# The last, 48-wide hidden tile of a feed-forward block: gate and up columns in one stationary operand

**Profiler page.** One profiled execution on the slowest core, in us unless ns is written; L12 is line 12 of the kernel. 1 busy time (PEld: TensorE's weight loads), 2 busy tenths in 40 slices (PEclk: granted clock), 3 DMA queues, 4 the chain that ended last, 5 costly groups with the idle time before them and its releaser, 6 DMA issues.

```text
span 1971.2 us, 31040 instructions
## 1 busy us (share of the span) xinstructions
PE 1804.0 (92%) x9958; PEld 1346.9 (68%) x9960; DVE 1038.4 (53%) x2462; ACT 652.8 (33%) x1349; POOL 1050.9 (53%) x1057
## 2 busy tenths in 40 slices
PE   6798998999989999999999898888898869999995
PEld 3455555655568888889888787777787845555553
DVE  6587456333234555445455565566565635555554
ACT  5620222222224444444444343334343322222220
POOL 0003777777777777720004644445444157777666
PEclk9898999999989999999999999999999979999998
DMA  6804334563668889875557877777777653333333
GB/s 207 257 10 144 136 127 167 186 231 140 241 219 282 280 282 283 276 215 174 170 176 221 262 237 227 235 233 233 221 233 223 187 156 113 107 109 100 101 96 104
DMA packets 261671, 374.55 MB, mean 190 GB/s; under 512 B 30357, under 2 KB 227081, under 8 KB 260617
## 3 DMA queue, kind: packets, MB, share of 16 engines
q1 hardware_dynamic: 211448, 227.51, 37.5%
q0 software_dynamic: 49920, 145.03, 22.3%
q10 hardware_dynamic: 144, 0.03, 0.0%
HBM read 189.47 MB, written 182.98 MB: 189 GB/s over the span
## 4 chain that ended last, share of the span: by engine, by line
PE 66%; DMA 15%; DVE 12%; issue 3%; SPq 2%; ACT 1%; DVEq 1%; POOL 1%; POOLq 0%; ACTq 0%
PE ps L1155 21%; DMA arena<-sorted_rows 14%; PE ps L1239 14%; PE ps L1172 11%; PE ps L1253 9%; PE ps L1228 5%; DVE arena L1026 2%; DVE xe L940 2%; PE ps L1141 1%; PE ps L1112 1%; PE ps L1079 1%; PE ps L1128 1%; SPq L437 1%; DVE xe L941 1%; DMA big<-in_x 1%
## 5 line engine op out<-in xcount | busy, mean ns | idle before, releaser
L511 POOL DMA_INDIRECT xe<-results,slots x512 | 528.2, 1032 | 580.2 <-DMA results<-arena 252.1
L1239 PE MATMUL ps<-arena 128*128 128x128 f32 x4608 | 589.4, 281 | 41.9 <-DVE arena L1009 40.5
L1239 PEld LDWEIGHTS ps<-arena 128*128 128x128 f32 x4608 | 539.9, 193 | 111.1 <-ACT arena L634 60.6
L1155 PE MATMUL ps<-arena,w 128*128 128x512 f32 (+1 forms) x768 | 345.8, 593 | 0.0
L500 POOL DMA_INDIRECT sorted_rows<-big,slots x256 | 258.4, 1010 | 83.8 <-issue 77.7
L1253 PE MATMUL ps<-big,arena 128*128 x1152 | 297.7, 381 | 0.3 <-DVE arena L1017 0.3
L500 POOL DMA_INDIRECT sorted_rows<-xe,slots x256 | 252.9, 988 | 78.0 <-issue 78.0
L925 DVE TENSOR_TENSOR arena<-arena,ps 128x512 f32<-128x512 f32 (+1 forms) x128 | 87.8, 686 | 356.0 <-ACT arena L602 355.0
L602 ACT ACTIVATE arena<-ps 128x512 f32<-128x512 f32 (+1 forms) x128 | 76.3, 596 | 574.3 <-PE ps L1155 573.4
L1009 DVE COPY arena<-big 128x512 f32 x576 | 230.2, 441 | 64.4 <-issue 64.1
L639 ACT ACTIVATE arena<-ps 128x256 f32<-128x256 f32 x288 | 110.4, 383 | 423.2 <-PE ps L1239 423.2
(11 more groups left out here) (156 smaller groups left out, 1162.0 us busy)
## 6 DMA issues: line engine op xcount, KB each, us to landing
arena<-sorted_rows SPq DMA_DIRECT2D x288, 288.0 KB, 3.8
results<-arena SPq DMA_DIRECT2D x288, 256.0 KB, 2.6
big<-in_x SPq DMA_DIRECT2D x32, 512.0 KB, 4.3
sorted_rows<-big SPq DMA_DIRECT2D x2, 4608.0 KB, 23.9
xe<-results,slots POOLq DMA_INDIRECT x512, 3.2
out<-xe SPq DMA_DIRECT2D x64, 128.0 KB, 2.0
sorted_rows<-big SPq DMA_DIRECT2D x48, 144.0 KB, 1.8
big<-in_wexp SPq DMA_DIRECT2D x1, 5632.0 KB, 18.6
```

The lines of the kernel that those rows point to most:

```text
L511: pool.indirect_dma_start(out=gathered_at[i % RING][:, k, :], out_offset=None, in_=results[half], in_offset=bass.IndirectOffsetOnAxis(ap=s ...
L1155: last = mm(ps[0:m, 2 + 2 * (s % 2) + u, :], w[:, u, c, lo:lo + m], src[:, c, :], start=c == 0, stop=c == DC - 1)
L1239: last = mm(ps[:, 2 + n % 2, (2 * s + u) * P:(2 * s + u + 1) * P], wgu[n % 2][:, s, at_w:at_w + INNER], rT[n % 2][:, (2 * s + c) * P:(2 * ...
```

**Starting point.**

| | us |
|---|---|
| median of 3 runs (lowest, highest) | 1974.25 (1972.17, 1979.03) |
| the profiled execution | 1973.12 |
| its span, first to last instruction | 1971.2 |
| PE busy | 1804.0 (92%) |
| DVE, ACT, POOL busy | 1038.4, 652.8, 1050.9 |
| mean granted clock of PE | 0.971 of 2.4 GHz |

**Task.**

```python
# branch 1: state-space layer and a gated FFN
u = rmsnorm(xn, ssm_w);  h_t = lam * h_(t-1) + B u_t;  x1 = xn + (C h + D u)
z = rmsnorm(x1, ffn_w)
gate = silu(z @ w1.T);  val = z @ w3.T          # w1, w3: 688 x 256
branch1 = x1 + (gate * val) @ w2.T              # w2: 256 x 688
# branch 2: mixture of experts, 32 experts of width 128, 8 per token, and a shared expert of width 256
routed = sum over the 8 experts chosen of weight * (silu(x We_gate) * (x We_up)) We_down
branch2 = routed + (silu(xn @ sh_gate.T) * (xn @ sh_up.T)) @ sh_down.T
```

**Patch.** The gate columns of the 48-wide tile become columns 0 to 47 of one stationary operand `w13_last`, the up columns its columns 64 to 111; columns 48 to 63 are set to zero. Two matmuls then write gate to partitions 0 to 47 and up to partitions 64 to 111 of one bank. ACT writes silu of the gate to partitions 64 to 111 of `gate`, DVE multiplies there, and the last 48 rows of w2 are loaded to partitions 64 to 111, so that the down product of s = 7 contracts over those. `w13` keeps 640 columns. The constants take 16 loads in place of 13, and the fold of the norm weight 6 instructions in place of 4.

```diff
-        w13 = sb("w13", [P, 2, DC, D_FF])
+        w13 = sb("w13", [P, 2, DC, FULL])                    # FULL = 640, REST = 48, UP_AT = 64
+        w13_last = sb("w13_last", [P, DC, UP_AT + REST])
...
-        def f_rows(s):
-            return P if s < CH - 1 else D_FF - (FT - 1) * P
+        def hidden_rows(s):
+            return slice(0, P) if s < CH - 1 else slice(UP_AT, UP_AT + REST)
...
-                             (shgu[:, :, :, :], shguT), (w13[:, :, :, :], w13T),
+                             (shgu[:, :, :, :], shguT), (w13[:, 0, :, :], w13T[:, 0, :, 0:FULL]),
+                             (w13[:, 1, :, :], w13T[:, 1, :, 0:FULL]),
+                             (w13_last[:, :, 0:REST], w13T[:, 0, :, FULL:]),
+                             (w13_last[:, :, UP_AT:], w13T[:, 1, :, FULL:]),
...
-                             (w2[0:D_FF - (FT - 1) * P, FT - 1, :], w2T[(FT - 1) * P:, :]),
+                             (w2[UP_AT:UP_AT + REST, FT - 1, :], w2T[FULL:, :]),
...
+            nc.gpsimd.memset(w13_last[:, :, REST:UP_AT], 0.0)
...
-                nc.scalar.activation(gate[s % 2][0:m, :], ps[0:m, 2 + 2 * (s % 2), :], ACT.Silu
+                nc.scalar.activation(gate[s % 2][hidden_rows(s), :], ps[0:m, 2 + 2 * (s % 2), :], ACT.Silu
...
+                up = 3 + 2 * (s % 2) if s < CH - 1 else 2 + 2 * (s % 2)
-                tt(h[c % HR][0:m, :], gate[s % 2][0:m, :], ps[0:m, 3 + 2 * (s % 2), :], ALU.mult).then_inc(h_made, 1)
+                tt(h[c % HR][at_p, :], gate[s % 2][at_p, :], ps[at_p, up, :], ALU.mult).then_inc(h_made, 1)
...
+                last = tsc(w13_last[:, c, :], w13_last[:, c, :], ffnw_col[:, c:c + 1], None, ALU.mult)
...
+                if s == CH - 1:
                     for c in range(DC):
-                        last = mm(ps[0:m, 2 + 2 * (s % 2) + u, :], w[:, u, c, lo:lo + m], src[:, c, :],
+                        last = mm(ps[0:UP_AT + REST, 2 + 2 * (s % 2), :], w13_last[:, c, :], zT[:, c, :],
                                   start=c == 0, stop=c == DC - 1)
...
-                w = shd[:, s, :] if s < 2 else w2[0:m, s - 2, :]
+                w = shd[:, s, :] if s < 2 else w2[at_p, s - 2, :]
...
-                    last = mm(ps[:, 6 + t // 2, (t % 2) * D:(t % 2 + 1) * D], h[c % HR][0:m, t * P:(t + 1) * P], w,
+                    last = mm(ps[:, 6 + t // 2, (t % 2) * D:(t % 2 + 1) * D], h[c % HR][at_p, t * P:(t + 1) * P], w,
```

More of the change, by code:

```diff
@@ L65, in build @@
     CH = FT + SHARED // P
-    HALF = CH // 2
+    FULL = (FT - 1) * P
+    REST = D_FF - FULL
+    UP_AT = 64
     FIRST = 9
@@ L282, in build @@
         block = ctx.enter_context(nc.Block())
-        CONSTS = 13
+        CONSTS = 16
         WEXP_LOADS = 1 + 1 + 4
-        def f_rows(s):
-            return P if s < CH - 1 else D_FF - (FT - 1) * P
+        def hidden_rows(s):
+            return slice(0, P) if s < CH - 1 else slice(UP_AT, UP_AT + REST)
         def group_rows(t, g):
@@ L348, in _ @@
                              (cT[:, :], CT), (ffnw_col[:, :], ffn_w_col),
-                             (shgu[:, :, :, :], shguT), (w13[:, :, :, :], w13T),
-                             (w2[:, 0:FT - 1, :], w2T[0:(FT - 1) * P, :].rearrange("(f p) d -> p f d", p=P)),
-                             (w2[0:D_FF - (FT - 1) * P, FT - 1, :], w2T[(FT - 1) * P:, :]),
+                             (shgu[:, :, :, :], shguT), (w13[:, 0, :, :], w13T[:, 0, :, 0:FULL]),
+                             (w13[:, 1, :, :], w13T[:, 1, :, 0:FULL]),
+                             (w13_last[:, :, 0:REST], w13T[:, 0, :, FULL:]),
+                             (w13_last[:, :, UP_AT:], w13T[:, 1, :, FULL:]),
+                             (w2[:, 0:FT - 1, :], w2T[0:FULL, :].rearrange("(f p) d -> p f d", p=P)),
+                             (w2[UP_AT:UP_AT + REST, FT - 1, :], w2T[FULL:, :]),
                              (shd[:, :, :], shdT)):
@@ L600, in gate_tile @@
                     act.wait_ge(h_made, c - 1)
-                m = f_rows(s)
-                nc.scalar.activation(gate[s % 2][0:m, :], ps[0:m, 2 + 2 * (s % 2), :], ACT.Silu
+                m = P if s < CH - 1 else REST
+                nc.scalar.activation(gate[s % 2][hidden_rows(s), :], ps[0:m, 2 + 2 * (s % 2), :], ACT.Silu
                                      ).then_inc(gate_ready, 1)
@@ L920, in h_tile @@
                 c = CH * g + s
-                m = f_rows(s)
+                at_p = hidden_rows(s)
+                up = 3 + 2 * (s % 2) if s < CH - 1 else 2 + 2 * (s % 2)
                 dve.wait_ge(gate_ready, c + 1)
@@ L974, in _ @@
             dve.wait_ge(consts_loaded, 16 * CONSTS)
+            dve.wait_ge(consts_made, 1)
             for c in range(DC):
@@ L987, in _ @@
                 for m in range(2):
-                    last = tsc(w13[:, m, c, :], w13[:, m, c, :], ffnw_col[:, c:c + 1], None, ALU.mult)
+                    tsc(w13[:, m, c, :], w13[:, m, c, :], ffnw_col[:, c:c + 1], None, ALU.mult)
+                last = tsc(w13_last[:, c, :], w13_last[:, c, :], ffnw_col[:, c:c + 1], None, ALU.mult)
             last.then_inc(w13_folded, 1)
@@ L1148, in gu_product @@
                     pe.wait_ge(h_made, c0 - 1)
[L1149 to L1153, removed]
+                if s == CH - 1:
                     for c in range(DC):
-                        last = mm(ps[0:m, 2 + 2 * (s % 2) + u, :], w[:, u, c, lo:lo + m], src[:, c, :],
+                        last = mm(ps[0:UP_AT + REST, 2 + 2 * (s % 2), :], w13_last[:, c, :], zT[:, c, :],
                                   start=c == 0, stop=c == DC - 1)
+                else:
+                    src = xT if s < 2 else zT
+                    w = shgu if s < 2 else w13
+                    lo = P * (s if s < 2 else s - 2)
+                    for u in range(2):
+                        for c in range(DC):
+                            last = mm(ps[:, 2 + 2 * (s % 2) + u, :], w[:, u, c, lo:lo + P], src[:, c, :],
+                                      start=c == 0, stop=c == DC - 1)
                 last.then_inc(gu_ready, 1)
```

**Outcome.** Run time went down by 1.3%.

| | before | after |
|---|---|---|
| median of 4 runs each, us (lowest, highest) | 1973.21 (1969.56, 1979.03) | 1947.74 (1944.0, 1952.9) |
| ratio of the two, 95% interval | | 0.9865 (0.9838 to 0.9892) |
| the profiled execution, its span | 1973.12, 1971.2 | 1952.9, 1951.2 |
| PE busy | 1804.0 | 1771.2 |
| mean granted clock of PE | 0.971 | 0.971 |

What follows compares the result with a forecast made beforehand. PE, back to back at each dense group's last hidden tile, was taken as the bound. Terms -1.2, 0, -14.2, -11.5, +1.3, +0.3, +0.5 sum to -24.8 us, forecast 1949.4 us (chance 0.68), spread 1945 to 1953, wider 1945 to 1955.5.

Steps and rivals of the forecast that it cites:

- The tile: Gate/up product of s = 7: halved matmuls save 1.72 us, full array form 0.32 more; 2.03 a group taken.
- Group 0: First dense group: h of s = 7 can move back only to the end of z, saving 1.17 us.
- Group 1: PE's wait for z grows from 2.51 to 4.5 us: saved 0, with low clock -1.7 to +1.7, taken at 0.
- Groups 2 to 8: Early dense groups: each of the seven gains the full 2.03 us, 14.2 together.
- Groups 9 to 15: Late dense groups: 2.03 us in each of 9 to 14, 12.2, less a tail of 0.7; group 15 nothing; net 11.5.
- POOL's ring: Gathers of the last groups, 10.1 to 10.4 us a tile, leave POOL no slack to the end: +0.7 us lost.
- Loads at the start: More, smaller packets ahead of the ninth group's x, at 15.6 ns per extra large packet: +0.9 to +1.9 us, taken +1.3.
- The expert stage: Starts about 14 us earlier, overlapping POOL's scatter longer, which slows its matmuls: +0.5 us.
- A: Rival: the array-form switch price stays or loads are exposed, 13 groups give 1.72 instead of 2.03; 1953.4 us, chance 0.15.
- B: Rival: more lost outside the tile (group 1's clock, the start, POOL's ring in more groups); about 1956 us, chance 0.12.
- C: Rival: z late in every steady group, low clock costing 3.3 us in each of 13; slower, 1992 us, chance 0.03.
- D: Rival: the two matmuls take as long as the four, only +2.1 us stays; 1976 us, chance 0.02.

Runs made afterwards that it cites:

- full-width kernel: Kernel before, with the four gate/up matmuls of s = 7 at 128 stationary columns (80 zero) instead of 48; 1973.35 us, ratio 0.9992.
- Early only: Both weight forms loaded, shared operand used in groups 0 to 8 only, the rest as in the kernel before; 1959.94 us, ratio 0.9926.
- down product over 128 rows: Changed kernel, its s = 7 down product contracting over 128 rows (80 of w2's zero) instead of 48; 1946.07 us, ratio 0.9855 to the kernel before.
- two narrow matmuls: Kernel before without the up product of s = 7, DVE reading gate's bank in its place; 1949.12 us, ratio 0.9867.
- four in two positions: Changed kernel, s = 7 product as four 48-column matmuls, gate to partitions 0-47 and up to 64-111 in turns; 1951.22 us, ratio 0.9878 to the kernel before.
- late only: Both weight forms loaded, shared operand used in groups 9 to 15 only, the rest as in the kernel before; 1960.79 us, ratio 0.9931.
- all at full form: Changed kernel, s = 7 down product and product with C both over 128 rows, zero-filled; 1933.83 us, ratio 0.98 to the kernel before.

**Why the prediction was right, point by point.**

**What bounds the kernel.** PE's own time at the end of each dense group. Right: the whole 2.03 came through in groups 3, 5, 6, 7 and 10 to 14 (53.8 to 51.8, 48.5 to 46.5), and 1.9 of it in group 9.

**The tile.** 2.03 forecast, 2.04 measured as the difference of steady groups, and both parts of it shown apart (1.71 and 0.32). The prediction took the extra 0.32 around the 48-wide rows as the price of another array form; the full-width kernel shows that. The sentence that the time goes with the moving columns and not with the stationary ones was too wide. It holds for matmuls that follow each other at one place of the array, as in the kernel before; in the two halves they overlap. Hence 1.71 of the 2.03 don't need a shared stationary operand, only gate and up in different halves, and just the last 0.32 needs the full form. The reason given for it, that 112 columns don't fit in half of the array, agrees with the form 128*112 and normal steps, but no width between 48 and 112 was run.

**z in time.** Right: at the ends of groups 2 to 7 and 9 to 14 PE has no wait for z, in all three traces of after.

**Group 0.** Right: -1.3 for -1.2. DVE's timeline after, z and then the h of s = 7:

```profile
140.56 1.14 DVE L923 TENSOR_SCALAR arena<-arena,rz 128x256 f32<-128x256 f32 x4
141.73 0.69 DVE L934 TENSOR_TENSOR arena<-arena,ps 48x512 f32<-48x512 f32 x1
```

The 1.17 of idle time ahead of h is gone, and h stands directly behind z. PE came earlier by more than that, and waits 2.28 for the ranks instead of 1.2 to 1.5. The gain isn't safe, though. Early only and the two traces with the down product over 128 rows are packed in group 0 as well, and it takes 57.2 to 57.3 there, as before. Some 1.2 us of that are in the shared product that opens the group, which takes 8.9 to 9.05 instead of 7.7 to 8.1: in the first trace with 128 rows the granted clock is still 0.50 from 99 to 101 us, after the change 0.99 from 98 to 100. The prediction had a term for the clock in group 1 only.

**Group 1.** Right: PE waits 3.87 + 0.41 = 4.3 for DVE, forecast 4.5, before 2.51, and against the two traces of before at undisturbed clock it gains nothing. Its PE timeline after:

```profile
200.18 1.99 PE L1187 MATMUL ps<-w,arena 128*128 128x256 f32 x8 [0.41 <-DVE arena L934]
...
206.04 1.09 PE L1123 MATMUL ps<-ident,arena 128*128 128x128 f32 x8 [3.87 <-DVE arena L923]
207.06 3.62 PE L1187 MATMUL ps<-w,arena 48*128 48x256 f32 x8
```

The down product behind the wait still runs mostly at the 1.2 GHz level, 3.62 for 3.78 before, and the shared one behind it takes 8.78 for 8.59. The low stretch cost the same in these two traces, which is the 0 that was chosen between the bounds of -1.7 and +1.7.

**Groups 2 to 8: -12.3 for -14.2.** The sum took 2.03 in all seven and missed the clock in one more place. In group 4 PE waits twice for DVE, before and after, and the steps behind differ. PE's timeline after, then the window around the down product (the clock follows PEclk's place), then that product before:

```profile
310.69 10.00 PE L1170 MATMUL ps<-arena,shgu 128*128 128x512 f32 x16 [3.50 <-DVEq L788]
...
330.63 3.42 PE L1187 MATMUL ps<-shd,arena 128*128 128x256 f32 x8 [1.75 <-DVE arena L934]
...
330.00:334.00 4.00, 3.37 (x9) 2.78 (x10) 2.64 (x9) 0.00 (x0) 3.09 (x4) 0.57 0.64 226
```
```profile
338.14 1.99 PE L1172 MATMUL ps<-shd,arena 128*128 128x256 f32 x8 [1.72 <-DVE arena L925]
...
338.00:340.00 2.00, 1.86 (x9) 1.66 (x10) 1.65 (x8) 0.00 (x0) 1.39 (x3) 1.00 0.52 192
```

The same product behind a wait of the same length (1.75 and 1.72) takes 3.42 at a granted clock of 0.57 and 1.99 at 1.00. It takes 3.42, 3.47 and 3.45 in the three traces of after and 1.99, 1.99 and 2.57 in those of before; 0.4 more is lost in the shared product ahead, 10.00 for 9.64. Group 4 gained 0.5 of its 2.03 (52.8 for 53.3 in the mean), and early only has 52.6. With the down product over 128 rows, with the two narrow matmuls and with the four in two positions group 4 is 51.3 to 51.4, 1.8 to 2.0 less than before. So the packing as such doesn't do it; what is left is where, against the waits, the low stretch falls, which no run set on its own. Group 2 gained 1.2 and group 8 2.5, each within 0.9 of 2.03.

**Groups 9 to 15: -12.7 for -11.5.** The missed size is POOL's ring in the tail. POOL's timeline after, gathers of the last groups:

```profile
1880.99 0.94 POOL L519 DMA_INDIRECT xe<-results,slots  x1 [1.57 <-DMA out<-xe]
...
1901.19 0.95 POOL L519 DMA_INDIRECT xe<-results,slots  x1 [0.34 <-DMA out<-xe]
```

Two tiles of gathers took 1901.19 - 1880.99 = 20.20, where 20.9 was reckoned (10.4 + 10.2 + 0.3). The last tile's gathers start 13.3 into group 15 in all three traces of after, as before. So the tail's +0.7 didn't come, and group 15 is 63.5 before and 63.3, 62.1 and 63.2 after. The step that failed is the fixed length of a tile's gathers. Most of its eight take 0.95 us, but before one of the first tile's took 1.34 and one of the second's 1.46; after, the first tile has no long one and the second only one of 1.1, in all three traces. Why the long ones moved is open.

**Loads at the start: +0.2 for +1.3.** The wait for the x of the ninth group starts at 30.79 on the chain, later than before, and is 7.79 long instead of 10.31. DVE's row that takes it, after, and the transfers of 20:40 us (packets, MB, share):

```profile
38.61 1.41 DVE L697 BATCH_NORM_STATS2 bn<-big 128x6 f32<-128x256 f32 x4 [8.89 <-DMA big<-in_x]
...
q1 hardware_dynamic: 5280, 5.45, 81.7%
```

DVE has that x at 38.61, 38.73 and 38.77, before at 38.79, 38.22 and 38.47: +0.2. In this trace 954 packets more carry the same bytes at a smaller share of the queue; over three traces each the share of 20:40 us is 81.3% before and 82.5% after, with 932 packets more. By my estimate that is 1.17% of 16 x 20 us over 932, or 4 ns a packet, not the 15.6 ns, and up to 51.8 for small ones, that I took from two stretches. The step that failed is this price. It rested on a difference of 9.5 ns a packet between the stretches, while in 0:20 us the same 3624 packets took 58.7% in one trace and 62.6% in the other, 3.4 ns apart. One thing stays open: early only and late only load both forms, 144 KB more, and there DVE has that x at 39.63 and 39.68, some 1.2 later than before.

**Fold: +0.3.** Right, 0.98 + 0.26 + 1.00 + 0.27 = 2.5 in four rows, and from the scan's end to the next row of the chain 2.20 for 1.94. Its first row after:

```profile
83.59 0.98 DVE L998 TENSOR_SCALAR w<-w,ffnw_col 128x640 f32<-128x640 f32 x2
```

**The expert stage: open.** It starts at 549.13, 550.39 and 549.96, before at 566.13, 563.10 and 562.71, so 14.2 us earlier in the mean (14 forecast). Its first row; under it two windows of the expert products, to be held against the earlier trace rows:

```profile
549.13 1.09 PE L1243 MATMUL ps<-ident,arena 128*128 128x128 f32 x4 [5.83 <-DMA arena<-sorted_rows]
...
620.00:856.00 236.00, 140.44 (x1104) 128.43 (x1104) 1.00 0.89 278
856.00:1040.00 184.00, 114.60 (x901) 104.83 (x902) 1.00 0.58 173
```

In the first trace of after the stage is 9 us longer, and slightly fewer products (1104 for 1125, 901 for 908) fit into the same windows. In the second, with the same excess, these windows hold as many as before (1123 and 916), and the shortfall is behind them (2224 for 2276 from 1040 to 1570). So the excess is not at the stage's start, and the longer overlap with the scatter, which is over by 856, can't be all of it. By kernel, stage in us:

| | starts at | stage |
|---|---|---|
| before, three traces | 563 to 566 | 1028.1, 1024.1, 1028.0 |
| full-width; late only | 562; 567 | 1029.5; 1028.2 |
| after, three traces | 549 to 550 | 1037.2, 1036.8, 1030.1 |
| two narrow; early only; two positions | 550; 555; 550 | 1034.8; 1034.1; 1030.5 |
| down over 128 rows, two traces | 547, 549 | 1028.4, 1027.9 |
| all at full form | 544 | 1025.3 |

PE's waits for rows from memory move with it. The waits of PE between 620 and 1570 us (total, times, longest), first trace of after and of before:

```profile
PE ps L1243 <- DMA arena<-sorted_rows: 34.7, 57, 2.4
```
```profile
PE ps L1228 <- DMA arena<-sorted_rows: 30.3, 51, 2.0
```

Over all fourteen traces the four with a stage of 1034 or more wait 34.7 to 37.8 us there, the ten others 25.8 to 31.9: in the mean 6.7 of the 7.7 us between them are waits for rows. Why those rows come later is open. Six traces that start at 549 to 555 are longer than the five that start late by 6 us on average; the three that start earliest, one of them only 0.3 us before the first trace of after, are as short as those. An earlier start alone is therefore not the cause. Chance draws aren't shut out either: three traces of after differ by 7 us among themselves. The timed runs bound the loss: with -26.9 elsewhere, ratios of 0.9865 and 0.9879 (-26.6 and -23.9 us of 1974) leave 0.3 to 3 for the stage, each with an interval of 4 to 5 either way. The forecast of +0.5 lies in it, and more can't be said.

**Rivals.** A (the switch price stays) fell with the 1.73 beside the new rows; B (more lost outside the tile) was half right in that more was lost, but in group 4's clock (1.5) and not in the three places it names; C (slower by the clock) and D (no halving) fell. That the forecast came out within 2 us is partly luck, because its misses cancel: groups 2 to 8 gave 1.9 less than forecast, while the start cost 1.1 and the end 1.2 less, and group 1 looks 1.0 better through one disturbed trace of before.

**What to carry to other kernels.**

Read what a small piece costs from the starts of its neighbours too: a matmul with fewer rows or columns can cost more than a full one, and here filling a product with zeros to the full form was worth 0.32 to 0.39 us each time. Terms read from neighbouring rows (the tile, group 0 and the wait of group 1) came out to 0.1 or 0.2 us in the kernel as changed; terms inferred from differences of windows (packets) or from the sum of variable transfers (gathers) did not. Compare stretches over several traces before believing one of them, where the clock or memory has a say.

**What the runs showed of the hardware.**

Two 48-column matmuls in the lower and the upper half of the columns run at the same time: 8 records take 1.85 us, as long as the 4 of one half alone. The Trainium skill (TensorE: Matmul & The Clock Gate, Part 3: Packing small matmuls) states that matmuls at different tile positions run concurrently in the array; the trace agrees.

Between full products, a product in form 128*48 costs 0.32 us more than a full one, counted with its two neighbours, and one in form 48*128 or 64*128 0.39. The Trainium skill (TensorEngine Tiling (Array Packing), Key Properties) says that a change of the tiling mode drains the engine; the longer steps agree with it. 112 columns (form 128*112) ran without such a cost. Not every row of another form pays, though: the four transposes in form 128*64 between full products, at 430.28 in the first trace of after, take 0.43 with normal steps of 0.86 for two records ahead and 1.73 behind. Whether that is so because they are transposes no run shows.

The same work behind nearly the same wait drew a clock of 1.00 or of 0.50 to 0.57 at the same place: in two executions of one kernel (group 1, 1.99 or 3.50 us for one product), and in two kernels that differ in the work ahead (group 4, 1.99 or 3.42).
